# Linear attention carries its history as one 128x144 sum; the last batch gets places of its own; operand parts leave in three transfers

### What does this kernel compute?

```python
x = L0_attn_x                       # (4, 1024, 128)
xn = layernorm(x)
# branch s: linear attention, 16 heads of 8, segments of 32 tokens
q, k, v = heads(rms(xn) @ Wq.T), heads(rms(xn) @ Wk.T), heads(rms(xn) @ Wv.T)
pq, pk = elu(q) + 1, elu(k) + 1
S_cum = cumsum over segments of (pk^T v)          # per head 8x8, kept for every segment
numer = pq @ S_excl + tril(pq pk^T) @ v           # = causal sum up to this token
denom = pq . (sum of pk up to this token) + EPS
x_out = xn + (numer / denom) @ Wo.T
gates = softmax([u . segment means (earlier segments), u . running mean])
s = gate_current * x_out + sum_n gates[n] * (pq @ S_cum[n])
# branch g: softmax attention over all tokens (16 heads of 8), then 8 experts, top 2
y = xn + softmax(q' k'^T / sqrt(8)) v' @ w_o + b_o
g = silu(y + sum over top-2 experts of weight * FFN_e(layernorm(y)))
out = x + s * g
```

### What was edited?

1. PREFIX0 and PREFIX1 lose the product with the last segment's state. In its place the earlier tiles' sum is kept as `carry`, 128 (head and key) x 16 x 9 (head, value and a column of ones). A new stage TURN_Q transposes the queries; AVERAGED becomes a TensorE stage with two products: transposed queries with `carry`, and keys with values for the next `carry`. VectorE masks the latter to the same head, adds it to `carry`, and adds the former to numerator and denominator.
2. The linear attention, router, experts and final stages of the last batch have tables of places of their own; the other tables have new places.
3. The six slots of the parts are written by three transfers instead of six, with slots of like parts next to each other in DRAM; the first two writes of the start are issued by ScalarE. In the first pair the ScalarE output `diff` alternates between two places. GpSimd sets most constants after the first cuts.

```diff
+RUNS = ((0, 3), (3, 5), (5, 6))
...
-          RETRIEVE0: "D", RETRIEVE1: "D", DIVIDED: "A", OUTPUT: "D",
+          RETRIEVE0: "D", RETRIEVE1: "D", DIVIDED: "A", OUTPUT: "D", TURN_Q: "A", AVERAGED: "D",
...
     for v in range(UNITS):
-        for stage, step in LINEAR_AT:
-            yield 8 * (v + PAIRS) + step, (stage, v, 0)
+        t = v - (UNITS - TILES)
+        for stage, step in LINEAR_AT if t < 0 else LAST_LINEAR_AT[t]:
+            if stage != TURN_Q or v % TILES:
+                yield 8 * (v + PAIRS if t < 0 else UNITS) + step, (stage, v, 0)
...
+        route = ROUTE_AT if b < B - 1 else LAST_ROUTE_AT
...
+        for n, ((stage, i, j), step) in enumerate(zip(expert_tokens(b), EXPERTS_AT if b < B - 1 else LAST_EXPERTS_AT)):
+            late = n - (len(EXPERTS_AT) - 2 * HT)
+            if b == B - 2 and late >= 0:
+                yield over + LATE_GATHER_AT[late], (stage, i, j)
+                continue
...
-        for stage, j, step in FINAL_AT:
-            yield over + step, (stage, b, j)
+        for stage, j, step in FINAL_AT if b < B - 2 else LATE_FINAL_AT if b < B - 1 else LAST_FINAL_AT:
+            yield (over if b < B - 1 else after) + step, (stage, b, j)
...
+        diff_b = fin[:, :, :].rearrange("p t d -> p (t d)").rearrange("p (a n) -> p a n", a=2)
+
+        def diff_of(i, j):
+
+            return diff_b if i == 0 and j % 2 else diff[:, :, :]
...
-        scratch = nc.dram_tensor("qk_parts", (2, B * H, QK_ROWS, T), BF16, kind="Internal").ap()
+        scratch = nc.dram_tensor("qk_parts", (2, B, len(K_PARTS), P, T), BF16, kind="Internal").ap()
...
+        def write_parts(engine, w, hp):
+            b, half = hp // 2, hp % 2
+            engine.wait_ge(parts_ready[w], hp + 1 if w < 2 else b + 1)
+            to = scratch[w, b][:, :, half * HALF:(half + 1) * HALF] if w < 2 else scratch_d[b]
+            for n, (first, last) in enumerate(RUNS):
+                size = last - first
+                if w:
+                    part = parts_of(w, hp)[:, 0:size, :]
+                else:
+                    part = parts_of(w, hp)[:, n:n + 1, :].broadcast_to([P, size, HALF])
+                engine.dma_start(to[first:last].rearrange("s p t -> p s t"), part)\
+                    .then_inc(first_keys_out if w == 1 and hp == 0 else parts_out[w], 16)
...
             def products(v):
                 pool.wait_ge(freed["qkexp_ready"], v + 1)
                 need(pool, freed["prodr_ready"], v)
+                need(pool, freed["avg_read"], v)
...
+                elif stage == TURN_Q:
+                    bank = job.take(act)
+                    need(act, freed["avg_read"], i)
+                    act.activation(pqT[:, :], bank[:, 0:P], ACT.Copy).then_inc(freed["pqT_ready"], 1)
...
                 elif stage == AVERAGED:
+                    bank = job.take(dve)
+                    t = i % TILES
+                    before, these = (bank[:, n * H * (DK + 1):(n + 1) * H * (DK + 1)].rearrange("p (h x) -> p h x", x=DK + 1)
+                                     for n in range(2))
+                    if t < TILES - 1:
+                        own = same_head[:, :].unsqueeze(2).broadcast_to([P, H, DK + 1])
+                        if t == 0:
+                            nc.vector.tensor_tensor(carry[:, :, :], these, own, ALU.mult).then_inc(carry_ready, 1)
+                        else:
+                            link(nc.vector.tensor_tensor(carry_add[:, :, :], these, own, ALU.mult))
+                            nc.vector.tensor_tensor(carry[:, :, :], carry[:, :, :], carry_add[:, :, :], ALU.add)\
+                                .then_inc(carry_ready, 1)
                     dve.wait_ge(num_ready, i + 1)
...
+                    if t:
+                        nc.vector.tensor_tensor(by_head(num), by_head(num), before[:, :, 0:DK], ALU.add)\
+                            .then_inc(freed["avg_read"], 1)
+                        dve.wait_ge(freed["avg_read"], i + 1)
...
             def prefix(bank, v, n):
                 for j in (2 * n, 2 * n + 1):
                     at = columns(bank, j)[:, :, 0:HW]
-                    ins = mm(at, tri[:, :], pv[:, 4 * j:4 * j + 4, :], True, v % TILES == 0)
-                    if v % TILES:
-                        ins = mm(at, last_seg[:, j, :], state[:, :, :], False, True)
+                    ins = mm(at, tri[:, :], pv[:, 4 * j:4 * j + 4, :])
                 return ins
...
+                elif stage == TURN_Q:
+                    pe.wait_ge(pq_ready, i + 1)
+                    full(pe.transpose(bank[:, 0:P], pqk[:, 0:D], ident[:, :]), stage)
+                elif stage == AVERAGED:
+                    b, t = i // TILES, i % TILES
+                    pe.wait_ge(pv_ready, i + 1)
+                    if t:
+                        pe.wait_ge(freed["pqT_ready"], (TILES - 1) * b + t)
+                        pe.wait_ge(carry_ready, (TILES - 1) * b + t)
+                        ins = mm(bank[:, 0:H * (DK + 1)], pqT[:, :], flat(carry))
+                    if t < TILES - 1:
+                        ins = mm(bank[:, H * (DK + 1):2 * H * (DK + 1)], pqk[:, D:2 * D], flat(v_t))
+                    full(ins, stage)
```

More of the change, by code:

```diff
@@ L60 @@
 (SCALED, NORMED, PROJECTED, PRODUCTS, MEANS, SEGMENTS, WEIGHTS, GATES, PREFIX0, PREFIX1, STATES, RETRIEVE0, RETRIEVE1,
- NUMERATOR, RETRIEVED, AVERAGED, DIVIDED, OUTPUT) = (
+ NUMERATOR, RETRIEVED, TURN_Q, AVERAGED, DIVIDED, OUTPUT) = (
     "scaled", "normed", "projected", "products", "means", "segments", "weights", "gates", "prefix0", "prefix1",
-    "states", "retrieve0", "retrieve1", "numerator", "retrieved", "averaged", "divided", "output")
+    "states", "retrieve0", "retrieve1", "numerator", "retrieved", "turn_q", "averaged", "divided", "output")
 NORMS, TURN_X, QUERIES, KEYS, VALUE, CUT, WRITE_PARTS, LOAD_X = (
@@ L101 @@
[L101 to L111, removed]
@@ new lines @@
+PAIR_AT = ((LOAD_PAIR, 4.77089), (VALUES, -0.58932), (SPLIT, 5.75426), (TURN, 6.07888), (LOAD_ROWS, 6.17751))
+SUMMED_AT = 7.64700
+SUMS_AT = 7.98957
+LINEAR_AT = ((SCALED, -3.73208), (NORMED, -1.79933), (PROJECTED, -0.04574), (PRODUCTS, 0.87703), (MEANS, 1.65644),
+    (SEGMENTS, 3.72075), (WEIGHTS, 4.64815), (PREFIX0, 4.82835), (GATES, 6.00301), (PREFIX1, 5.16158), (NUMERATOR,
+    6.03076), (STATES, 5.75666), (RETRIEVE0, 7.27610), (RETRIEVE1, 7.83667), (RETRIEVED, 9.66245), (TURN_Q,
+    4.24118), (AVERAGED, 6.52106), (DIVIDED, 9.75886), (OUTPUT, 10.67884))
@@ new lines @@
+EXPERTS_AT = (15.48971, 16.77473, 17.00125, 18.48091, 20.46489, 20.49302, 21.44502, 21.94541, 22.64379, 22.77107,
[5 rows of a table added]
+LAST_LINEAR_AT = (((SCALED, -2.66548), (NORMED, -1.83474), (PROJECTED, 0.34803), (PRODUCTS, 0.90000), (MEANS,
+    1.36573), (SEGMENTS, 2.61355), (WEIGHTS, 2.91916), (PREFIX0, 2.36694), (GATES, 4.11457), (PREFIX1, 3.98469),
+    (NUMERATOR, 4.96700), (STATES, 5.25888), (RETRIEVE0, 6.95712), (RETRIEVE1, 7.61946), (RETRIEVED, 8.27238),
+    (TURN_Q, 7.52308), (AVERAGED, 8.42213), (DIVIDED, 11.31597), (OUTPUT, 11.81247)), ((SCALED, 1.83331), (NORMED,
+    3.05004), (PROJECTED, 8.33919), (PRODUCTS, 8.37110), (MEANS, 10.19321), (SEGMENTS, 11.38243), (WEIGHTS,
+    12.28904), (PREFIX0, 9.71250), (GATES, 13.41389), (PREFIX1, 13.53273), (NUMERATOR, 15.26377), (STATES,
+    14.15921), (RETRIEVE0, 14.75294), (RETRIEVE1, 15.18869), (RETRIEVED, 15.83023), (TURN_Q, 12.02738), (AVERAGED,
+    16.09213), (DIVIDED, 16.65517), (OUTPUT, 17.53972)), ((SCALED, 10.31980), (NORMED, 13.37139), (PROJECTED,
+    15.97993), (PRODUCTS, 17.24340), (MEANS, 16.51245), (SEGMENTS, 17.33845), (WEIGHTS, 18.01346), (PREFIX0,
+    18.24811), (GATES, 19.94949), (PREFIX1, 18.75313), (NUMERATOR, 20.03174), (STATES, 19.88338), (RETRIEVE0,
+    20.61781), (RETRIEVE1, 21.07027), (RETRIEVED, 23.88326), (TURN_Q, 17.46288), (AVERAGED, 20.67539), (DIVIDED,
+    23.99701), (OUTPUT, 26.75857)), ((SCALED, 17.07632), (NORMED, 20.02963), (PROJECTED, 21.98253), (PRODUCTS,
+    22.53193), (MEANS, 25.14841), (SEGMENTS, 28.35787), (WEIGHTS, 28.43312), (PREFIX0, 26.29769), (GATES, 29.14607),
+    (PREFIX1, 27.30083), (NUMERATOR, 29.15500), (STATES, 29.04443), (RETRIEVE0, 29.68538), (RETRIEVE1, 29.71121),
+    (RETRIEVED, 33.12282), (TURN_Q, 26.71359), (AVERAGED, 30.40283), (DIVIDED, 32.09613), (OUTPUT, 33.78368)),
+    ((SCALED, 24.47826), (NORMED, 27.97656), (PROJECTED, 29.91285), (PRODUCTS, 31.55685), (MEANS, 33.00117),
+    (SEGMENTS, 33.52209), (WEIGHTS, 35.83576), (PREFIX0, 35.40736), (GATES, 36.89100), (PREFIX1, 36.17974),
+    (NUMERATOR, 38.04243), (STATES, 36.61691), (RETRIEVE0, 37.83911), (RETRIEVE1, 37.96281), (RETRIEVED, 38.42777),
+    (TURN_Q, 34.12219), (AVERAGED, 38.15311), (DIVIDED, 41.20045), (OUTPUT, 41.70023)), ((SCALED, 33.65883),
+    (NORMED, 37.30102), (PROJECTED, 38.58918), (PRODUCTS, 42.36412), (MEANS, 41.20325), (SEGMENTS, 41.70797),
+    (WEIGHTS, 42.00091), (PREFIX0, 42.55502), (GATES, 43.18917), (PREFIX1, 43.29626), (NUMERATOR, 46.04220),
```

(96 more changed lines are left out.)

114 lines of the change are left out of this document (77 added, 37 removed), and 14 rows, old and new, of tables (EXPERTS_AT, LAST_EXPERTS_AT).

### Where does the old version spend its time?

One profiled execution on the slowest core, in us unless ns is written; L12 is line 12 of the kernel. 1 busy time (PEld: TensorE's weight loads), 2 busy tenths in 40 slices (PEclk: granted clock), 3 DMA queues, 4 the chain that ended last, 5 costly groups with the idle time before them and its releaser, 6 DMA issues.

```text
span 1586.3 us, 25556 instructions
## 1 busy us (share of the span) xinstructions
PE 1279.6 (81%) x7825; PEld 596.9 (38%) x7825; DVE 923.4 (58%) x3169; ACT 1011.0 (64%) x2117; POOL 553.5 (35%) x683
## 2 busy tenths in 40 slices
PE   3168878889988979978898979988999999567980
PEld 2011212123444434423344434433444445356760
DVE  7345655458765554589765554589545453863544
ACT  0168776886676858856676758866888887213440
POOL 5100103013523252345423252345422223664446
PEclk9569887888999989978999989988999999758995
DMA  1410022100223333110323233110322322034521
GB/s 40 120 53 26 8 65 73 33 14 18 90 67 96 94 109 95 55 47 20 100 67 97 85 112 95 55 47 22 105 80 80 83 66 72 24 98 126 153 63 37
DMA packets 139388, 110.70 MB, mean 70 GB/s; under 512 B 13891, under 2 KB 119284, under 8 KB 139252
## 3 DMA queue, kind: packets, MB, share of 16 engines
q1 hardware_dynamic: 135156, 100.67, 22.4%
q0 software_dynamic: 4096, 8.40, 1.7%
HBM read 79.00 MB, written 29.62 MB: 68 GB/s over the span
## 4 chain that ended last, share of the span: by engine, by line
PE 48%; DVE 18%; ACT 14%; issue 8%; POOL 6%; SPq 4%; DMA 3%; POOLq 0%; DVEq 0%; ACTq 0%
PE psum L1365 44%; ACT ebuf L876 6%; DVE diff L1183 6%; ACT diff L891 5%; SPq L590 2%; ACT hid L908 2%; POOL parts L784 1%; POOL z_rows L758 1%; POOL y_rows L769 1%; PE psum L1443 1%; DVE acc L1351 1%; POOL qk_r L798 1%; POOL parts L802 1%; DMA w_buf<-in_L_ffn_W_dram 1%; DMA qs<-mrows 1%
## 5 line engine op out<-in xcount | busy, mean ns | idle before, releaser
L876 ACT ACTIVATE ebuf<-psum 128x512 f32<-128x512 f32 x1024 | 553.5, 613 | 110.3 <-PE psum L1365 107.1
L1183 DVE CUSTOM_DVE_ANT_0 diff<-psum,diff 128x512 f32<-128x512 f32 x512 | 332.9, 688 | 337.0 <-PE psum L1365 196.0
L891 ACT ACTIVATE diff<-psum 128x1024 f32<-128x1024 f32 x256 | 265.3, 1036 | 117.7 <-PE psum L1365 99.0
L1365 PE MATMUL psum<-ks,qs 48*128 48x512 bf16 x1024 | 230.8, 422 | 84.1 <-DMA ks<-kd_parts 28.9
L1365 PE MATMUL psum<-ebuf,vbuf 128*32 128x512 f32 x2048 | 297.1, 661 | 0.6 <-ACT ebuf L876 0.6
L1365 PE MATMUL psum<-qs,ks 51*128 51x512 bf16 x1024 | 257.7, 406 | 42.3 <-ACT ebuf L876 36.1
L778 POOL COPY vbuf<-v_all 128x64 f32<-128x64 f32 x64 | 13.0, 235 | 408.2 <-ACT ot L887 408.2
L822 POOL TENSOR_TENSOR prod<-prod 128x512 f32<-128x512 f32 x32 | 40.7, 1273 | 320.7 <-DVE prod L1050 320.5
L1365 PEld LDWEIGHTS psum<-ks,qs 48*128 48x128 bf16 x1024 | 52.4, 95 | 260.2 <-issue 96.0
L1365 PEld LDWEIGHTS psum<-qs,ks 51*128 51x128 bf16 x1024 | 65.4, 95 | 217.3 <-ACT ebuf L876 148.4
L908 ACT ACTIVATE hid<-psum,b_tile 128x128 f32<-128x128 f32 x368 | 105.1, 379 | 49.8 <-PE psum L1365 49.6
(11 more groups left out here) (250 smaller groups left out, 1844.6 us busy)
## 6 DMA issues: line engine op xcount, KB each, us to landing
w_buf<-in_L_ffn_W_dram SPq DMA_DIRECT2D x160, 256.0 KB
qk_parts<-parts SPq DMA_DIRECT2D x96, 128.0 KB, 2.4
qs<-qk_parts SPq DMA_DIRECT2D x64, 96.0 KB, 2.3
ks<-qk_parts SPq DMA_DIRECT2D x64, 96.0 KB, 2.2
ebuf<-in_L_ffn_W_dram SPq DMA_DIRECT2D x24, 256.0 KB, 3.6
rows_in<-z_rows SPq DMA_DIRECT2D x44, 128.0 KB, 2.2
y_rows_dram<-rows_out SPq DMA_DIRECT2D x44, 128.0 KB, 1.8
kd_parts<-parts SPq DMA_DIRECT2D x24, 128.0 KB, 2.4
```

The lines of the kernel that those rows point to most:

```text
L876: act.activation(ebuf[:, g % 2, 2 * half + hd, :], score[n % SCORE_BANKS][:, :], ACT.Exp, scale=ATT_SCALE).then_inc(exp_done, 1)
L891: act.activation(diff[:, :, :], bank[:, 0:2 * HALF].rearrange("p (a n) -> p a n", a=2), ACT.Relu)\
L1183: ins = nc.vector.tensor_tensor_reduce(diff[:, hd, :], bank[:, hd * HALF:(hd + 1) * HALF], diff[:, hd, :], 1.0, LOWEST, ALU.add, ALU.max, ...
L1365: return pe.matmul(dst, lhsT, rhs, start=first, stop=last, **kw)
```

### What were the times without the change?

| what | value |
|---|---|
| time, median of 3 | 1593.87 us (1587.13 to 1594.99) |
| the profiled execution's own time | 1588.01 us, span 1586.3 us |
| TensorE (PE) matmul busy | 1279.6 us, 81% |
| VectorE (DVE) busy | 923.4 us, 58% |
| ScalarE (ACT) busy | 1011.0 us, 64% |
| GpSimd (POOL) busy | 553.5 us, 35% |
| chain that ended last | PE 48%, DVE 18%, ACT 14%, issue 8%, POOL 6%, SPq 4%, DMA 3% |
| one VectorE product out of PSUM, 128x512 (prodr) | 688 ns |

### What was expected?

TensorE was taken to set the pace, busy 178 of 200 us in the middle. Carry 30, start 6, maxima loop 2 and tail 4 sum to 42 us, from 1593.87 to 1552 us, range 1515 to 1582.

### Did it help?

Faster: a run takes 3.7% less time than it did.

The kernel after takes 1533.35 us (median of 4, 1529.95 to 1540.17), the kernel before 1594.14 us beside it: ratio 0.963, with an interval of 0.959 to 0.968. In a second set of runs it took 1539.21 us against 1595.73 us (0.967, 0.961 to 0.973). The profiled executions fell from a span of 1586.3 to 1528.2 us.

A forecast was written before the change was run, and what follows sets the result against it.

The forecast's parts named there:

- its 30 us for the carry: Tiles of linear attention: two thirds to three quarters of TensorE's 42 us saving counted as gain, 30 us.
- TensorE's saving: Prefix stages: state product out, transpose and two 144-column products in; about 1.5 us a tile, 28 tiles, 42 us.
- The strongest way to the other side: Averaging stage: bank held and new waits stall TensorE, 2 us in each of 28 tiles, near 1610 us; slower 0.05.
- VectorE's busy share as room: Middle: VectorE, busy 113 of 200 us, has room for three or four added operations, perhaps 1 us a tile.
- the three steps that the forecast counted: Averaging stage: AVERAGED holds a ring bank until GpSimd's sums and three VectorE steps are through.
- The term of the tail: Tail: placed for itself, it may give 4 us more than its share of the tiles.
- The 6 us for fewer issues and a second queue at the start: Start: of 25 us between first key parts and the load after their writes, 6 us may be saved; bytes stay.
- The loop of maxima: Start: 2.6 us a round; second place for ScalarE's output saves only 2 us, as the PSUM bank must come free.

### Why was the forecast right, and where its terms were wrong?

The change made the kernel 56 to 61 us faster (1594.14 to 1533.35 us, and 1595.73 to 1539.21 us beside later runs). The forecast was 42 us faster, 1552 us, in a range from 1515 to 1582. Cut at the first and the last unit of the softmax attention, it had 8 us for the start, 22.5 for the middle (its 30 us for the carry, for 21 of 28 tiles) and 11.5 for the tail (the carry's other seven tiles and 4 us); the profiles lost 13.1, 22.4 and 22.6 us, the middle 12.9 by a second profile of the new kernel.

The main cause is the carry, at places where its averaging stage holds nothing up; next to it stand the places of the last batch and the start. With the carry taken out of the new kernel and all else kept, it took 1571.38 us, 32 to 38 us more than with it (1539.21 and 1533.35). With the averaging stage of the first three batches alone moved from 6.52 to 7.45, in steps of the list (8 to a unit), everything else as in the new kernel, it took 1595.39 us: 56 us slower, and no faster than the kernel before. So the saved products pay only where VectorE's averaging does not stand in front of work that TensorE waits for. That place is needed but was not enough: in the old table, with the stage at 6.5, the carry left the time where it had been (1595.53 against 1592.16 us).

1. TensorE's saving was sized right. The forecast counted 42 us less for 28 tiles, with 1.2 us a tile for what comes. The state product took 76.5 us; the transpose and the two 144-column products that replace it take 9.9, 12.4 and 12.0 us, 1.2 us a tile: 42.2 us less. Two thirds to three quarters of that, 30 us, was expected to arrive; 32 to 38 us did.

2. The strongest way to the other side, that averaging now holds a ring bank until VectorE is through and that this stalls TensorE, with 1610 us, was the real hazard, and it is as large as the gain. (2 us in each of 28 tiles are 56 us; 1610 us is that with the 42 us saved taken off, not "beyond what is saved", which would be 1650.) The averaging stage of 24 tiles moved by 0.93 of a step cost 56 us, 2.3 us a tile.

   The carry built into the old kernel at the old places made it slower: 1635.44 us against 1595.27. There VectorE waited 70.5 us for averaging products, and TensorE idled 205 us between the first and the last unit, against 153 before. With the stage moved from 7.453 to 6.5 (and the transpose from 4.241 to 3.8) it took 1595.53 us; the transpose alone moved changed nothing (1636.88 us). The forecast gave slower a chance of 0.05 and took VectorE's busy share as room. That step does not hold: between the first and the last unit VectorE was busy 759 us with the stage at 6.52 and 754 us with it at 7.45, and the time differed by 53 us. Its seven averaging steps, 1.9 us a tile, run in order and hold up the maximum behind them, and the bank comes free only with the sixth, not after the three steps that the forecast counted. That the new kernel's place avoids this was not read in the forecast; there it had luck. The rest of a new place's harm shows as slower products: with the stage at 7.45 TensorE was busy 1101.9 us on the instructions that took 1065.9 us with it at 6.52, at granted clocks of 0.89 and 0.92. What made the clock fall was not tried.

3. The term of the tail, 4 us beyond its tiles' share of the carry, was too small. The tail fell from 264.6 to 242.0 us. The new places without the carry bring it to 249.7, so the carry's share is 8 us, near the 7.5 in the forecast, and the places are worth 15 us without it. With the last batch alone put back to old places it was 265.7 us: with the carry in, the last batch's places are worth 24 us. Of these, 14 us lie between the last unit and the end of the scatter (114.6 us at old places, 100.5 in the new kernel) and 9 in the experts behind it: at the old places the chain ran through GpSimd's gathers for the third batch (from 1325.9 to 1338.2 us), which stood in the list ahead of the products that linear attention waited for. That the gathers alone cost the 14 us was not tried, and in the kernel before (110.7 us for this stretch) they do not stand on the chain. The forecast gave the tail's order no reading of its own.

4. The 6 us for fewer issues and a second queue at the start: fewer issues are at most half of what came of it. With six transfers again the first unit began at 75.9 us, with three at 75.1 and 75.4; before at 88.2. A third of the start's 13.1 us was not in the sum. Before, VectorE's small steps on 128x8 values took up to 1.4 us where they take 0.17 us after, because GpSimd no longer fills its constants at that moment; the first key parts were ready 4.5 us earlier. The term itself, between these parts and the landing of the load that follows, came to 4.8 us (3.5 in the second profile); 2.4 us of it remain with six transfers. Of those, ScalarE's queue takes over at least the last six writes of the queries, which SyncE issued before from 54.0 to 57.9 us, at the end of its row; what it is worth against the new layout and the second key parts' own buffer was not separated.

5. The loop of maxima was expected to give 2 us, since the maximum's PSUM bank has to come free. The reading was right, the size short: a round fell from 2.57 to 2.02 us, now two VectorE steps (1.38 us) and the next product (0.63 us) in turn, which is 3.9 us by the first unit.

6. The middle came out near its term (22.4 or 12.9 us against 22.5), and by the mechanism of the forecast, but only under a condition that it did not have. Against the kernel without the carry, at the same new places, the carry gives 23.6 us there: TensorE is busy 26.0 us less and idles as long (152 and 155 us). In the old table, with the averaging stage at 6.5, it is busy 20.5 us less than before and idles 25.6 us more. The new places without the carry give nothing there (1244.2 us against 1233.5 before, whose profiled execution was 6 us under its median).

Open stay the 7 us in time between three and six transfers, which lie within overlapping intervals, which of the stages' other new places matter, and why the clock fell with the averaging stage late.

### What carries over to other kernels?

When a product moves into a new stage, count what the reader's engine must do before that stage's bank comes free, and look at which work stands behind it in that engine's order; a new stage wants a place where nothing urgent of the slower engine follows at once. Test the place by itself: here one number of one table was worth 56 us, more than the 42 us of TensorE work that the stage saved. And in a tail, see whose work an idle engine does first: transfers of the batch that is nearly done can stand, as in the old places of the last batch, in front of the products that the last batch waits for.

### What did the runs show of the hardware?

A VectorE step with one tensor input of 128x8 values was held up while GpSimd filled memory. In the kernel before (VectorE, then GpSimd; start, length):

```profile
7.05 1.39 DVE L976 TENSOR_SCALAR rtmp<-var 128x8 int32<-128x8 int32 x1
8.47 1.40 DVE L977 TENSOR_SCALAR rs<-rtmp 128x8 int32<-128x8 int32 x1
...
10.11 0.17 DVE L983 TENSOR_TENSOR rtmp<-rtmp,var 128x8 f32<-128x8 f32 x1
10.30 0.99 DVE L984 TENSOR_SCALAR rtmp<-rtmp 128x8 f32<-128x8 f32 x1
```

```profile
7.04 1.37 POOL L720 MEMSET ks<- 32x1536 bf16 x1
8.47 1.37 POOL L721 MEMSET ks<- 32x1536 bf16 x1
9.90 1.37 POOL L720 MEMSET ks<- 32x1536 bf16 x1
```

And in the kernel after, where GpSimd waits with these fills until VectorE has its first normed rows:

```profile
6.92 0.17 DVE L1085 TENSOR_SCALAR rtmp<-var 128x8 int32<-128x8 int32 x1
7.13 0.17 DVE L1086 TENSOR_SCALAR rs<-rtmp 128x8 int32<-128x8 int32 x1
```

The steps with one tensor input end when the fill ends (8.44 and 8.41 us, 9.87 and 9.84, 11.29 and 11.27). Moved to 16.98 us, the first fill met a later step of VectorE instead: four instructions of 128x128 took 2.07 us where they had taken 1.12. The Trainium skill ("GPSIMD Engine Reference", Specifications) says that GpSimd shares its SBUF interfaces with VectorE, and that VectorE's instructions in a two-port mode or with two SBUF inputs contend. The single-input steps were held (1.39 against 0.17 us), which agrees if they ran in a two-port mode; no run here shows the mode. The step with two tensor inputs at 10.11 us ran in 0.17 us inside a fill, so for that form, against a fill, the trace does not agree, and the measurement decides.

The Trainium skill ("PSUM — Partial Sum Buffer", Engine vs sequencer instructions) states that VectorE's queue is strictly first in, first out. The trace agrees: with the carry at old places a maximum whose product had ended at 565.64 us started at 567.33 us, behind the averaging.

TensorE's granted clock was lower with the averaging stage at 7.45, where it idled 172 us between the first and the last unit, than at 6.52, where it idled 155 us: 0.89 against 0.92, a mean over stretches at its two levels (1.2 and 2.4 GHz). The same 6,600 instructions took 36 us more of busy time. The sum of the idle time does not settle the clock: with the carry at old places TensorE idled 205 us at 0.90.
